# Expert layers of a four-layer decoder: each tile's rows gathered through lists of tokens, in place of a table scattered by slot

### What is the reference?

```python
scores = xf @ gate_w                                   # [2048, 8]
topk_scores, topk_idx = jax.lax.top_k(scores, 2)
topk_probs = jax.nn.softmax(topk_scores, axis=-1)
weight = jnp.sum(jax.nn.one_hot(topk_idx, 8) * topk_probs[..., None], axis=1)
h = silu(jnp.einsum('td,edh->eth', xf, w1)) * jnp.einsum('td,edh->eth', xf, w2)
out_e = jnp.einsum('eth,ehd->etd', h, w3)
out = jnp.einsum('etd,te->td', out_e, weight)
```

### Which lines change?

The scatter and the zeroing of the first table are gone. The normalised rows are stored to HBM in the order of the tokens, by two plain DMAs. The slot of each pair is split into a low part (0 to 127) and a high part (0 to 45). VectorE compares both with a row of numbers, which gives one-hot matrices, multiplies the high one by the token's number, and TensorE multiplies the two and sums over all 32 blocks of pairs: the product is a 128 x 46 list of the token in each slot. GpSimd gathers each tile's 256 rows with two indirect DMAs through two columns of the list. One-hots are made in four quarters, with two buffers. Empty slots hold token 0. The rank of the first half no longer ends ahead of the second half's pick: slots are computed once for both halves. Transposes and gate products of a half follow each other directly. The results are stored with slot p of each 128 on partition p. Numbers 0 to 127 and the tokens' numbers are made in the setup.

```diff
     def tensor_rank(self, pe, h):
...
-        out = k.mixed[:, 0:(n + 1) * E]
+        out = (k.misc if h else k.mixed)[:, 0:(n + 1) * E]
...
+    def tensor_lists(self, pe, q):
+
+        k, nc, m = self.k, self.k.nc, 2 * self.QUARTER
+        pe.wait_ge(*self.hot_ready(q + 1))
+        if q == 0:
+            pe.wait_ge(*self.misc_drained(3))
+        for i in range(m):
+            ins = nc.tensor.matmul(k.misc[:, 0:self.LISTS], self.hot_low[:, q % 2, i, :], self.hot_high[:, q % 2, i, :],
+                                   start=(q == 0 and i == 0), stop=(q == 3 and i == m - 1))
+        ins.then_inc((self.hot_used if q < 3 else self.misc_full).sem, 1)
...
     def tensor_tile(self, pe, i):
-        pe.wait_ge(*self.loaded[i % self.RING](16 * self.loads * (i // self.RING + 1)))
-        pe.wait_ge(*self.mixed_drained(2 + i))
+        pe.wait_ge(*self.fetched[i % self.RING](32 * (i // self.RING + 1)))
+        pe.wait_ge(*self.mixed_drained(1 + i))
...
         for h in range(2):
             self.tensor_transpose(pe, h)
-        for h in range(2):
             self.tensor_route(pe, h)
         for h in range(2):
             self.tensor_rank(pe, h)
+        for q in range(4):
+            self.tensor_lists(pe, q)
...
+    def vector_slots(self, dve, order):
...
+        step(nc.vector.tensor_tensor(t["square"], spread(t["count"], 2, E), spread(k.starts, 1, E), ALU.is_gt))
+        step(nc.vector.tensor_reduce(t["tiles"], t["square"], AX.X, ALU.add))
+        step(nc.vector.tensor_tensor(t["square"], k.upto, spread(t["tiles"], 1, E), ALU.mult))
+        step(nc.vector.tensor_reduce(t["end"], t["square"], AX.X, ALU.add))
+        step(nc.vector.tensor_tensor(t["begin"], t["end"], t["tiles"], ALU.subtract))
+        step(nc.vector.tensor_scalar(t["begin"], t["begin"], float(self.SLOTS), None, ALU.mult))
+        dve.wait_ge(*self.misc_drained(3))
+        step(nc.vector.tensor_tensor(r["rank"], r["rank"], spread(t["begin"], 1, NT), ALU.add))
+        step(nc.vector.tensor_tensor(t["sel"], r["is"], spread(r["rank"], 2, 2), ALU.mult))
+        step(nc.vector.tensor_reduce(t["slotf"], t["sel"], AX.X, ALU.add))
+        step(nc.vector.tensor_scalar(t["high"], t["slotf"], -(P - 1) / 2, 1.0 / P, ALU.add, ALU.mult))
+        step(nc.vector.tensor_scalar(t["high"], t["high"], self.WHOLE, None, ALU.add))
+        step(nc.vector.tensor_scalar(t["high"], t["high"], -self.WHOLE, None, ALU.add))
+        step(nc.vector.scalar_tensor_tensor(out=t["low"], in0=t["high"], scalar=-float(P), in1=t["slotf"], op0=ALU.mult,
+                                            op1=ALU.add))
+
+    def vector_hot(self, dve, order, q):
+
+        k, nc, t, m = self.k, self.k.nc, self.t, 2 * self.QUARTER
+        low, high, token = (v.rearrange("p n j -> p (n j)")[:, q * m:(q + 1) * m]
+                            for v in (t["low"], t["high"], k.token))
+        if q >= 2:
+            dve.wait_ge(*self.hot_used(q - 1))
+        out = self.hot_high[:, q % 2]
+        order.mark(nc.vector.tensor_tensor(out, spread(k.iota[:, 0:self.LISTS], 1, m), spread(high, 2, self.LISTS),
+                                           ALU.is_equal))
+        order.mark(nc.vector.tensor_tensor(self.hot_low[:, q % 2], spread(k.iota, 1, m), spread(low, 2, P),
+                                           ALU.is_equal))
+        order.wait()
+        nc.vector.tensor_tensor(out, out.bitcast(F32), spread(token, 2, self.LISTS), ALU.mult)\
+            .then_inc(self.hot_ready.sem, 1)
+
+    def vector_lists(self, dve):
+        k, nc = self.k, self.k.nc
+        dve.wait_ge(*self.misc_full(4))
+        nc.vector.tensor_copy(self.t["lists"], k.misc[:, 0:self.LISTS]).then_inc(self.misc_drained.sem, 1)
+        nc.vector.tensor_copy(self.t["slot"], self.t["slotf"]).then_inc(self.slots_ready.sem, 1)
...
         for h in range(2):
             self.vector_pick(dve, order, h)
-            self.vector_slots(dve, order, h)
-        self.vector_table(dve, order)
+        self.vector_slots(dve, order)
+        for q in range(4):
+            self.vector_hot(dve, order, q)
+            if q == 1:
+                self.vector_table(dve, order)
+        self.vector_lists(dve)
         self.vector_tile(dve, 0)
...
-            if i < 2:
-                self.vector_weights(dve, order, i)
-                self.vector_results(dve, order, i)
+            if i == 1:
+                self.vector_weights(dve, order)
...
-        act.dma_start(k.table_y[i * self.SLOTS:(i + 1) * self.SLOTS, :].rearrange("(p c) d -> p c d", c=2),
+        act.dma_start(k.table_y[i * self.SLOTS:(i + 1) * self.SLOTS, :].rearrange("(c p) d -> p c d", c=2),
...
-    def gpsimd_scatter(self, pool, h):
-        k, nc = self.k, self.k.nc
-        pool.wait_ge(*self.slots_ready(h + 1))
-        apart(pool, k)
-        for t in range(self.HALF):
-            for j in range(2):
-                nc.gpsimd.indirect_dma_start(
-                    k.table_x, bass.IndirectOffsetOnAxis(self.t["slot"][:, h, j, t:t + 1], 0),
-                    self.xn[:, h * self.HALF + t, :], None).then_inc(self.scattered.sem, 16)
+    def gpsimd_fetch(self, pool, i):
+        k, nc, s = self.k, self.k.nc, i % self.RING
+        if i >= self.RING:
+            pool.wait_ge(*self.mixed_full(1 + i - self.RING + 1))
+            apart(pool, k)
+        for c in range(2):
+            nc.gpsimd.indirect_dma_start(
+                self.x_tile[:, s, c, :], None, k.table_x,
+                bass.IndirectOffsetOnAxis(self.t["lists"][:, 2 * i + c:2 * i + c + 1], 0))\
+                .then_inc(self.fetched[s].sem, 16)
...
-        pool.wait_ge(k.table_zeroed, 16 * k.ZERO_PARTS)
-        for h in range(2):
-            self.gpsimd_scatter(pool, h)
+        pool.wait_ge(*self.rows_stored(32))
+        pool.wait_ge(*self.misc_drained(4))
+        apart(pool, k)
+        for i in range(self.TILES):
+            self.gpsimd_fetch(pool, i)
...
-        row = sp.value_load(self.t["row"][0:1, i:i + 1], min_val=0, max_val=self.ROWS - self.SLOTS)
         e = sp.value_load(self.t["expert"][0:1, i:i + 1], min_val=0, max_val=E - 1)
         done = self.loaded[s].sem
-        sp.dma_start(self.x_tile[:, s], k.table_x[bass.ds(row, self.SLOTS), :].rearrange("(p c) d -> p c d", c=2))\
-            .then_inc(done, 16)
...
-        if self.weights_free is None:
-            k.zero_table(sp, self.m)
+        for h in range(2):
+            sp.wait_ge(*self.normed(h + 1))
+            apart(sp, k)
+            rows = slice(h * self.HALF, (h + 1) * self.HALF)
+            sp.dma_start(k.table_x[rows.start * P:rows.stop * P, :].rearrange("(n p) d -> p n d", p=P),
+                         self.xn[:, rows, :]).then_inc(self.rows_stored.sem, 16)
         sp.wait_ge(*self.table_ready(1))
-        sp.wait_ge(*self.scattered(16 * 2 * NT))
-        apart(sp, k)
```

More of the change, by code:

```diff
@@ L170, in __init__ @@
         self.route = {n: sb("route_" + n, shape)[:] for n, shape in dict(
[L171 to L177, removed]
@@ L178, in __init__ @@
-        for h in range(2):
-            self.route_halves[h]["is"] = sb(f"route_is{h}", [P, 2, half, E])[:]
-            self.route_halves[h]["place"] = sb(f"route_place{h}", [P, half, 8], U32)[:]
-        tiles = SparseExperts.TILES + 1
-        self.table = {n: sb("table_" + n, shape)[:] for n, shape in dict(
-            base=[P, E], p=[P, NT, 2], count=[P, E], square=[P, E, E], tiles=[P, E], end=[P, E], begin=[P, E], back=[P, 2, half],
-            wide=[1, tiles, E], at=[1, tiles]).items()}
@@ L185, in __init__ @@
[L185 to L190, removed]
+            stats=[P, NT, 6], mv=[P, NT, 2], var=[P, NT], rstd=[P, NT], ss=[P, NT], norm=[P, NT], z=[P, NT],
@@ new lines, in __init__ @@
+            rz=[P, NT], placef=[P, NT, 2]).items()}
+        self.route["place"] = sb("route_place", [P, NT, 8], U32)[:]
+        self.route["hot"] = sb("route_hot", [P, 2, (2 * half + 1) * E], BF16)[:]
+        tiles, lists = SparseExperts.TILES, SparseExperts.LISTS
+        self.table = {n: sb("table_" + n, shape)[:] for n, shape in dict(
+            base=[P, E], p=[P, NT, 2], count=[P, E], square=[P, E, E], tiles=[P, E], end=[P, E], begin=[P, E],
+            sel=[P, NT, 2, E], slotf=[P, NT, 2], low=[P, NT, 2], high=[P, NT, 2], wide=[1, tiles, E],
+            at=[1, tiles]).items()}
@@ new lines, in __init__ @@
+        self.table["slot"], self.table["lists"] = sb("table_slot", [P, NT, 2], U32)[:], sb("table_lists", [P, lists], U32)[:]
+        self.table["expert"] = sb("table_expert", [1, tiles], I32)[:]
+        self.starts, self.upto = sb("moe_starts", [P, E])[:], sb("moe_upto", [P, E, E])[:]
+        self.iota, self.token = sb("moe_iota", [P, P])[:], sb("moe_token", [P, NT, 2])[:]
+        self.number = sb("moe_number", [P, 1])[:]
+        self.hot_high = sb("moe_hot_high", [P, 2, NT // 2, lists], F32R)[:]
@@ L203, in __init__ @@
         self.apart = ctx.enter_context(nc.semaphore("apart"))
-        self.table_zeroed = ctx.enter_context(nc.semaphore("table_zeroed"))
```

(100 more changed lines are left out.)

69 lines of the change are left out of this document (18 added, 51 removed).

### What does the profiler show before the change?

The page is one execution under the profiler, slowest core; times in us unless marked ns, Lnnn a source line. Parts: engine busy times, 40 slices in busy tenths (PEclk is TensorE's granted clock), DMA queues, the critical chain, the costliest instruction groups (busy, mean ns, idle before and its releaser), DMA issues. The chain is left out here.

```text
span 1873.8 us, 30364 instructions
## 1 busy us (share of the span) xinstructions
PE 1429.6 (76%) x9882; PEld 1057.6 (56%) x9882; DVE 862.2 (46%) x2219; ACT 745.1 (40%) x1761; POOL 314.4 (17%) x338
## 2 busy tenths in 40 slices
PE   1508959999779999999998259689999389972590
PEld 0407936666556666666666159456666267752480
DVE  4412245664445555555554412356563455533342
ACT  0103415455346666666665024235545145540110
POOL 2170052320100000000000510403210100005206
PEclk9858979999889999999999579789999599995795
DMA  5415511220200000000020045201100011110342
GB/s 199 189 45 152 178 51 47 63 57 13 82 1 4 4 0 3 3 3 0 3 60 1 32 127 161 78 24 41 46 20 10 26 24 24 28 31 30 125 150 67
DMA packets 76363, 103.09 MB, mean 55 GB/s; under 512 B 14276, under 2 KB 60376, under 8 KB 75240
## 3 DMA queue, kind: packets, MB, share of 16 engines
q1 hardware_dynamic: 60184, 80.17, 14.2%
q0 software_dynamic: 6144, 12.60, 2.2%
q10 hardware_dynamic: 9936, 9.05, 1.4%
HBM read 62.06 MB, written 27.82 MB: 48 GB/s over the span
## 5 line engine op out<-in xcount | busy, mean ns | idle before, releaser
L1690 DVE TENSOR_REDUCE attn_neg_max<-scores 128x4 f32<-128x1024 f32 (+1 forms) x192 | 216.6, 1131 | 116.2 <-PE scores L1456 78.7
L1827 ACT ACTIVATE shared<-probs_ps 128x512 f32<-128x512 f32 (+1 forms) x384 | 195.4, 560 | 112.2 <-PE probs_ps L1477 108.5
L2302 ACT ACTIVATE shared<-scores,wide_neg_max 128x384 f32<-128x384 f32 x256 | 151.9, 593 | 162.1 <-DVE wide_neg_max L2237 123.8
L1477 PE MATMUL probs_ps<-attn_q,attn_k_own 128*128 128x256 f32 (+1 forms) x768 | 193.9, 363 | 0.0
L2237 DVE TENSOR_REDUCE wide_neg_max<-scores 128x1 f32<-128x384 f32 x256 | 130.7, 552 | 51.0 <-PE scores L2138 50.1
L1477 PEld LDWEIGHTS probs_ps<-attn_q,attn_k_own 128*128 128x128 f32 x768 | 145.2, 196 | 9.8
L1098 POOL DMA_INDIRECT w_up<-moe_table_y,table_result x96 | 92.6, 965 | 310.9 <-DMA moe_table_y<-w_up 282.4
L695 PE MATMUL scores<-xnt_stage,w_up 128*128 128x256 f32 x552 | 138.6, 396 | 3.3 <-DVE xnt_stage L900 2.1
L250 POOL TENSOR_SCALAR ln_var<-ln_mv 128x2 f32<-128x2 f32 (+2 forms) x41 | 9.5, 231 | 784.3 <-DVE ln_mv L242 763.8
L1456 PE MATMUL scores<-attn_k_own,attn_q 128*128 128x512 f32 x256 | 139.2, 604 | 0.0
L678 PE MATMUL mixed<-ident,w_up 128*128 128x128 f32 x138 | 28.0, 287 | 135.9 <-DMA xnt<-moe_biases 90.1
(11 more groups left out here) (268 smaller groups left out, 2604.7 us busy)
## 6 DMA issues: line engine op xcount, KB each, us to landing
w_up<-in_l_up SPq DMA_DIRECT2D x69, 256.0 KB, 2.8
attn_k_own<-attn_work SPq DMA_DIRECT2D x192, 64.0 KB, 2.0
w_up<-moe_table_x SPq DMA_DIRECT2D x69, 128.0 KB, 2.1
moe_table_y<-w_up ACTq DMA_DIRECT2D x69, 128.0 KB, 3.1
moe_table_x<-attn_k_own SPq DMA_DIRECT2D x2, 4096.0 KB, 15.8
w_down<-in_l_down SPq DMA_DIRECT2D x2, 2048.0 KB, 9.0
attn_work<-in_l_mask SPq DMA_DIRECT2D x8, 512.0 KB, 4.4
attn_ctx<-in_ctx_t SPq DMA_DIRECT2D x24, 128.0 KB, 2.5
```

What stands on the lines that cost most here:

```text
L1477: ins = nc.tensor.matmul(heads[:, i, seen], self.m.k_own[:, s, g, 2 * pair + i, kt * P:(kt + 1) * P], self.m.q[:, s, g, seen], start=False ...
L1690: nc.vector.tensor_reduce(self.m.neg_max[:, qt, :, g], scores, AX.X, ALU.max, negate=True).then_inc(self.scores_drained.sem, 1)
L1827: nc.scalar.activation(out, scores, ACT.Exp, scale=float(1 / np.sqrt(HD))).then_inc(self.probs_drained.sem, 1)
L2302: nc.scalar.activation(self.probs[:, p % 2, n, :], k.scores[:, n, 0:S + MEM], ACT.Exp, bias=self.neg_max[:, p % 2, n:n + 1], accum_out=sel ...
```

### How long did it take before?

| | |
|---|---|
| time, median of 3 runs (lowest to highest) | 1873.34 us (1872.23 to 1875.13) |
| the profiled execution: its time / its span | 1875.85 us / 1873.8 us |
| TensorE matmuls busy | 1429.6 us (76%) |
| VectorE busy | 862.2 us (46%) |
| ScalarE busy | 745.1 us (40%) |
| GpSimd busy | 314.4 us (17%) |
| scatters, all three layers (GpSimd busy, count) | 92.6 us, 96 |
| share of the scatters in the chain that ended last | 3% of the span |
| a scatter, issue to landing | 2.2 us, median |
| gathers of the results (GpSimd busy, count) | 92.6 us, 96 |
| a tile's rows, loaded from the table, issue to landing | 2.1 us, median |

### What did the forecast say?

TensorE bounds the tile loops, but serial scatters hold up each loop's start. Savings of 25.5, 23.5 and 25.5 us, plus 2 to 3 a layer and a weights block, about 82, less 1 to 2 for constants: 1,792 us, range 1,780 to 1,807.

### What happened to the run time?

Change in run time: -4.2%.

The changed kernel takes 1795.89 us (median of 4 runs, 1795.04 to 1797.02) against 1873.09 us for the kernel before (4 runs, 1872.23 to 1875.13): a ratio of 0.958, 95% interval 0.9568 to 0.9591. The profiled executions have spans of 1795.2 and 1873.8 us.

A forecast was written before the change was run, and what follows sets the result against it.

The forecast's parts named there:

- The main term: Ahead of each layer's first tile: 21.5 us in place of 45 to 47, saving 25.5, 23.5 and 25.5 us.
- the next term: Between statistics and picks: interleaving transposes and gate products, no slot work between picks, give 2 to 3 us more a layer.
- The price of the new path: From the second half's picks to the first tile: ranks, small steps, one-hots, expert table, lists and fetches take 21.5 us.
- The one-hots: VectorE's comparisons and products ahead of each first tile: a quarter takes 2.2 us, four take 8.8.
- the small steps: Some 15 small VectorE steps after the second half's picks in each layer: 4 us.
- the landing of the fetches: Ahead of each first tile, after two fetches of 2.5 us: their landing takes 2.3 us.
- A second block of small steps that turn scores into weights disappears from the gated loop: At the gated loop's start: a second weights block disappears, counted within about 82 us saved in all, no size of its own.
- The loops stay as they are: Tile loops of the three expert layers: unchanged, with the wait for the fetches falling on the first tile only.
- The constants in the setup: In the setup: making the constants may cost 1 to 2 us.
- The removed zeroing of the table lay under other work: Zeroing of the first table: it ran under other work; no saving was put down for its removal.
- Two fetches every 2.52 us keep ahead even of the gated loop: Tile loops: GpSimd's two fetches a tile keep ahead even of gated tiles, which come every 2.85 us.
- The prediction's way to the other side: Fetches at 4.5 us a pair delay all 69 tiles, one-hots cost double: about 1,900 us; chance of slower 0.03.

### Why was the prediction right, and where it missed?

The prediction was 1,792 us with a range of 1,780 to 1,807; the kernel takes 1795.89 us. It had about 82 us saved, less 1 to 2, and 77 were (78.6 between the two traces). The main term was right in mechanism and in size: 74.5 us forecast for the stretches between the picks and the first tile, 73.4 measured. That the whole came so near is in part luck: the next term gave 1.8 us where 6 to 9 had been put down, and 5.1 us that nobody had forecast came from the parts behind the expert layers.

**The main cause.** 32 scatters a layer stood alone on the path between the routing and the first expert tile: 32 x 1.26 = 40 us, in which TensorE had 0.7 to 1.4 us of work. The change takes them off it and puts 22 us of list making and two fetches in their place. From the second half's picks to the first tile's transposes it was 47.3, 44.9 and 46.8 us in the three layers and is 22.0, 21.8 and 21.7: 73.4 of the 78.6 us between the two traces. With half of the scatters left out of the kernel before, it took 1813.63 us (one run) in place of 1874.79: 61.2 us for 48 scatters, 1.27 each.

**The price of the new path** was forecast at 21.5 us a layer and measured at 21.7 to 22.0. The one-hots were right: a quarter takes 2.2 us from start to start, as forecast. (The comparison over 1,024 elements took 1.22 us and 1.24 had been put down; an operation over 368 elements lasts 0.54, but the next starts 0.46 after it, where 0.45 had been put down.) Around them the terms were off and cancelled, here in the first layer. The last quarter's eight products with the copy behind them took 2.15 us (1.5 forecast, TensorE at 1.2 GHz), and 0.9 us passed between the copy and GpSimd's first fetch, for which nothing had been put down; the small steps took 3.75 us (4 forecast) and the landing of the fetches 1.8 (2.3 forecast). With the comparison of 1,024 elements made twice in each quarter the kernel took 1811.49 us, 15 us more for 12 of them, so the one-hots are on the path with every microsecond. The Trainium skill, page "VectorE: DVE Perf Modes", section "The TRN2 errata — SBUF-src ops pay a fixed extra latency per instruction", has for an fp32 addition of two tensors (N + 151) / 0.96 ns. An estimate by it for these comparisons and products is 1,224 ns for 1,024 elements and 541 for 368, and the trace agrees with 1.22 and 0.54 us.

**The step that missed: interleaving transposes and gate products, and no slot work between the two picks, give 2 to 3 us more a layer.** From a layer's statistics to its picks the gain was 2.4 us in the first layer, 0.45 in the gated one, and the softmax layer lost 1.1: 1.8 us in all, where 6 to 9 had been put down. The two halves of the step pull against each other. With the old order of transposes and products put back in the changed kernel, these stretches took 0.9 us more in the first layer, but 3.0 and 1.2 us less in the softmax and the gated layer. In that kernel they are 1.5 to 1.95 us shorter than in the kernel before, which leaves at most that for the other half of the step, no slot work between the picks. The interleaving loses 3.3 us of it again. In the gated layer the gate products of the second half now start 16.0 us after the statistics, behind that half's transposes, where they started after 14.9, and VectorE waits 2.8 us for them at its second pick. In the first layer, which scores by a cosine, VectorE has longer to do for the first half, which would cover that; this is read from the traces and not tested. The interleaving is no part of the gain: without it the kernel took 1795.77 us.

**"A second block of small steps that turn scores into weights disappears from the gated loop"**: it did, but what it is worth isn't shown. No run tests it alone, and the gated loop came out 1.3 us longer.

**"The loops stay as they are"**: in the sum they did, 0.95 us more over all three. They came out 2.5 us shorter, 2.1 longer and 1.3 longer, mostly by the clock at their start. In the first layer one tile's up products run at 1.2 GHz (3.78 us) where two did; in the other two layers it is two where it was one, at 1.9 us a tile. The Trainium skill, page "TensorE: Matmul & The Clock Gate", Part 1 ("The HAM clock gate"), says that the throttled clock is the default and that activity releases it. The trace agrees: with 18 transposes that nobody reads put on TensorE in the stretch ahead of each first tile, in which it had stood still, the softmax layer's first up products took 1.99 us in place of 3.78, and the kernel took 1790.8 us.

**The 5.1 us that nobody had forecast.** The parts between an expert layer and the next, attention above all, account for 2.65 and 1.33 us less, though the change alters only the places of the results in the table from which they are gathered. The part behind the last loop accounts for 1.15 less, nearly all of it behind VectorE's last addition. In variants of the changed kernel that have the same code there, the part behind the first layer took 787.0 to 791.4 us (788.5 in the changed kernel, 791.2 before), so its 2.65 us are no more than such kernels differ by. The granted clock differs in it: from 24 to 52 us behind the last result it was 0.82 before and is 0.94, though in the 24 us ahead of that it was 0.64 and is 0.57. Whether the clock makes all of it isn't shown.

**The constants in the setup** were to cost 1 to 2 us; the first layer's statistics start 0.8 us later.

**"The removed zeroing of the table lay under other work"**: right. With its 10 MB of writes and the wait for them put back, the kernel took 1797.99 us, 1 to 2 us above and within the uncertainty.

**"Two fetches every 2.52 us keep ahead even of the gated loop"**: right, but the room is narrower than the prediction had it. It argued from GpSimd's pace alone. With a third fetch for each tile the kernel took 1840.0 us: the gated loop grew by 21 us, near the 20 by which 3.77 us of fetches a tile exceed 2.85, but the two other loops, at 3.74 us a tile, grew by 17 together. Of these, 12 stand ahead of the last tiles, whose rows came late: in the first layer their packets took 0.62 us each in place of 0.13. The changed kernel has such packets as well (0.56 in place of 0.15 us in the first layer, 0.46 in place of 0.17 in the gated one), hidden by its ring of four. The prediction's way to the other side (fetches slowed down so far that they hold up all 69 tiles) needed 4.5 us a pair; a pair took 2.5.

### What carries over to other kernels?

Where a row permutation stands between two stages, count what its issue costs on the path, not its bytes: here 32 indirect DMAs at 1.26 us each stood alone on it, while of the same rows fetched tile by tile only the first tile's two fetches are on it. Computing the inverse list (which token sits in this slot) by one-hot products lets the gather be spread under the work that uses it; it pays as long as the making of the list (here 17 us from the picks to the copy of the lists) is shorter than the scatters it saves (40 us), and the gather of a tile shorter than the tile. Moving work off the path moves the clock of what follows as well: judge parts of 2 us by their own stretch in the trace, not by the total.

### What did the runs show of the hardware?

- An indirect DMA of 128 rows of 512 bytes takes GpSimd 0.95 us and 0.30 us to the next, the same for scatter and gather (0.96 and 0.95 in the two traces), and it is the same 1.25 us beside a busy VectorE and DMA engines 60% busy in the tile loops.
- From issue to landing a scatter took 2.2 us in the median. The Trainium skill, page "DMA: Bandwidth & Descriptors", section "Anatomy of one DMA — SWDGE (gpsimd) path", gives 2.0 us plus the bytes over 436 GB/s. An estimate by it for 64 KB is 2.15 us, and the trace agrees.
- The packets of the last fetches of a loop take three to four times as long as the others (0.56 in place of 0.15 us in the first layer of the changed kernel, 0.46 in place of 0.17 in the gated one, where no other load is issued beside them but the tiles' own weights). The cause is open.
- Eight products of 128 x 128 by 128 x 46, with one-hots of 32 bits, take 1.90 us at a granted clock of 0.50.
